# One f32 load tile and two bf16 tiles in the weight preparation, and fillers one step later

**Profile.** One profiled execution on the slowest core, in us unless ns is written; L12 is line 12 of the kernel. 1 busy time (PEld: TensorE's weight loads), 2 busy tenths in 40 slices (PEclk: granted clock), 3 DMA queues, 4 the chain that ended last, 5 costly groups with the idle time before them and its releaser, 6 DMA issues.

```text
span 2371.9 us, 28615 instructions; the slowest of 8 cores (2338.8 to 2371.9 us)
## 1 busy us (share of the span) xinstructions
PE 1699.1 (72%) x8793; PEld 623.4 (26%) x8793; DVE 665.3 (28%) x1515; ACT 1499.9 (63%) x1821; POOL 166.5 (7%) x324
## 2 busy tenths in 40 slices
PE   1358988888888645657775588888888884477773
PEld 1232322322223221123332132322322222122221
DVE  3441111122223242124554211111111113213554
ACT  3337777777777634636663477877787773385554
POOL 0000001010000100000000000010010100000000
PEclk9757777999999867878887699999999896699887
DMA  3330000001111031114554200000000002302443
GB/s 115 125 98 11 13 12 18 12 19 37 44 33 50 17 110 63 40 60 162 176 182 150 71 13 16 13 18 15 15 17 13 18 12 75 93 12 95 158 162 134
DMA packets 51590, 148.04 MB, mean 62 GB/s; under 512 B 14193, under 2 KB 15857, under 8 KB 51442
## 3 DMA queue, kind: packets, MB, share of 16 engines
q1 hardware_dynamic: 31986, 91.41, 12.5%
q0 software_dynamic: 19456, 54.81, 6.7%
HBM read 108.17 MB, written 33.82 MB: 60 GB/s over the span
## 4 chain that ended last, share of the span: by engine, by line
PE 50%; ACT 20%; issue 13%; DVE 11%; DMA 6%; ACTq 1%; DVEq 0%; SPq 0%; POOL 0%; POOLq 0%
PE psS L499 11%; ACT pt L511 10%; PE psO L522 5%; PE psM L522 5%; PE psO L528 4%; PE psM L528 4%; PE psM L423 4%; PE psM L454 3%; PE psO L423 3%; PE psO L454 3%; PE psS L664 2%; ACT fbuf L541 2%; PE psS L736 2%; DMA rbsb<-rrd 2%; PE psO L262 2%
## 5 line engine op out<-in xcount | busy, mean ns | idle before, releaser
L511 ACT ACTIVATE pt<-psS 128x1024 bf16<-128x1024 f32 x1024 | 1030.4, 1023 | 515.8 <-PE psS L505 420.2
L505 PE MATMUL psS<-qf,kf 64*128 64x512 bf16 x1024 | 432.4, 423 | 0.0
L499 PE MATMUL psS<-qf,kf 64*128 64x512 bf16 x1024 | 432.2, 422 | 0.0
L522 PE MATMUL psO<-pt,vp 128*65 128x512 bf16 x512 | 216.2, 422 | 103.3 <-ACT pt L511 100.4
L522 PE MATMUL psM<-pt,vp 128*65 128x512 bf16 x512 | 213.9, 418 | 101.5 <-ACT pt L511 99.6
L262 PE MATMUL psO<-idn_s,wc 128*128 128x128 bf16 x464 | 60.8, 304 | 233.5 <-DVE wc L249 139.4
L499 PEld LDWEIGHTS psS<-qf,kf 64*128 64x128 bf16 x1024 | 95.6, 94 | 484.0 <-issue 484.0
L736 PE MATMUL psS<-slotB,lnxt 128*128 128x512 bf16 x512 | 160.8, 485 | 82.1 <-ACT lnxt L367 80.8
L528 PE MATMUL psO<-pt,vp 128*65 128x512 bf16 x512 | 216.5, 423 | 0.0
L528 PE MATMUL psM<-pt,vp 128*65 128x512 bf16 x512 | 213.0, 416 | 0.0
L664 PE MATMUL psS<-slotA,aofm 128*128 128x512 bf16 x512 | 129.3, 398 | 16.7 <-ACT psS L687 11.5
(11 more groups left out here) (114 smaller groups left out, 1875.6 us busy)
## 6 DMA issues: line engine op xcount, KB each, us to landing
xt<-x SPq DMA_DIRECT2D x64, 512.0 KB, 4.4
rbsb<-rrd POOLq DMA_DIRECT2D x128, 128.0 KB, 2.9
xp<-xt POOLq DMA_DIRECT2D x32, 512.0 KB, 3.4
xt<-xp SPq DMA_DIRECT2D x32, 512.0 KB, 4.0
out<-xt POOLq DMA_DIRECT2D x32, 512.0 KB, 2.9
wraw<-wu SPq DMA_DIRECT2D x16, 512.0 KB, 3.9
wraw<-wf SPq DMA_DIRECT2D x16, 512.0 KB, 3.9
fbuf<-x SPq DMA_DIRECT2D x16, 512.0 KB, 5.7
```

What stands on the lines that cost most here:

```text
L499: p.op("pe", lambda e: e.matmul(psS[sp][:, 0:512], kf[par][0:64, kc * 128:(kc + 1) * 128], qf[par][0:64, q0:q0 + 512], start=True, stop=Tr ...
L505: p.op("pe", lambda e: e.matmul(psS[sp][:, 512:1024], kf[par][64:128, kc * 128:(kc + 1) * 128], qf[par][64:128, q0:q0 + 512], start=True, ...
L511: p.op("act", lambda e: e.activation(pt[sp][:, :], psS[sp][:, :], AF.Exp, scale=SCALE), reads=[PSS[sp]], writes=[f"pt{sp}"], tag=f"u{uidx} ...
L522: p.op("pe", lambda e: e.matmul(psA[0:65, 0:512], vp[par][:, kc * 130:kc * 130 + 65], pt[sp][:, 0:512], start=(kc == 0), stop=(kc == KCN - 1),
```

**Starting point.**

- time, median of 2 runs: 2356.93 us (2356.46 to 2357.39)
- the profiled execution: 2373.43 us, span of its slowest core 2371.9 us
- TensorE matmuls busy: 1699.1 us (72%)
- ScalarE busy: 1499.9 us (63%)
- VectorE busy: 665.3 us (28%)
- transposes of weight blocks (L262): 60.8 us busy, 233.5 us idle just before them, 139.4 of it until the cast L249
- exponentials (L511): 1030.4 us busy, 515.8 us idle just before them

**Task.**

```python
def attn(x, Wk, Wq, Wv, Wu, bu):          # 16 heads of 64
    keys    = x @ jnp.triu(Wk).T
    queries = x @ jnp.tril(Wq).T
    values  = x @ Wv.T
    att = softmax(queries @ keys^T * 0.125)   # per head
    return (att @ values) @ Wu.T + bu
def ffn(x, weight, disha):
    pooled = x.reshape(*x.shape[:-1], 16, 64).sum(axis=-2)
    return x @ weight.T + pooled @ disha

x = x + layernorm(attn(layernorm(x), Wk, Wq, Wv, Wu, bu))   # x: (16, 2048, 1024) f32
x = x + layernorm(ffn(layernorm(x), weight, disha))
```

**Change tried.** Before, two f32 load tiles (wraw0, wraw1) take turns and all blocks are cast into one bf16 tile (wc2). After it there is one f32 tile, wraw0, and two bf16 tiles, wc2 and wc2b, take turns. FILL_START goes from 7 to 8. The small preparation for the second entry's first heads keeps wraw0 and wc2.

```diff
-    wraw = [sb("wraw0", [128, D], F32), sb("wraw1", [128, D], F32)]
-    wc2 = sb("wc2", [128, D], BF16)
+    wraw = [sb("wraw0", [128, D], F32)] * 2
+    wcp = [sb("wc2", [128, D], BF16), sb("wc2b", [128, D], BF16)]
+    wc2 = wcp[0]
...
-                wr = wraw[(fb + widx) % 2]
-                wrk = f"wraw{(fb + widx) % 2}"
+                wi = (fb + widx) % 2
+                wc = wcp[wi]
+                wck = f"wc2{wi}"
+                wr = wraw[0]
                 p.dma("sync", lambda e: e.dma_start(
                     wr[:, lo * 128:hi * 128],
                     wd[fb * 128:(fb + 1) * 128, lo * 128:hi * 128]),
-                    writes=[wrk], tag=f"{tagp}_ld{fb}")
+                    writes=["wraw0"], tag=f"{tagp}_ld{fb}")
                 p.op("dve", lambda e: e.tensor_copy(
-                    wc2[:, lo * 128:hi * 128], wr[:, lo * 128:hi * 128]),
-                    reads=[wrk], writes=["wc2"], tag=f"{tagp}_c{fb}")
+                    wc[:, lo * 128:hi * 128], wr[:, lo * 128:hi * 128]),
+                    reads=["wraw0"], writes=[wck], tag=f"{tagp}_c{fb}")
...
                 for dc in range(lo, hi):
                     p.op("pe", lambda e, dc=dc: e.matmul(
                         psO[:, dc * 128:(dc + 1) * 128],
-                        wc2[:, dc * 128:(dc + 1) * 128],
+                        wc[:, dc * 128:(dc + 1) * 128],
                         idn[:], start=True, stop=True),
-                        reads=["wc2", "idn"], writes=["psO"],
+                        reads=[wck, "idn"], writes=["psO"],
                         tag=f"{tagp}_t{fb}_{dc}")
...
-        FILL_START = 7
+        FILL_START = 8
```

More of the change, by code:

```diff
@@ L257, in th @@
                     p.op("dve", lambda e: e.tensor_mul(
-                        wc2[:, fb * 128:(fb + 1) * 128],
-                        wc2[:, fb * 128:(fb + 1) * 128], mkt[0][:, 0:128]),
-                        reads=["mkt0", "wc2"], writes=["wc2"], tag=f"{tagp}_m{fb}")
+                        wc[:, fb * 128:(fb + 1) * 128],
+                        wc[:, fb * 128:(fb + 1) * 128], mkt[0][:, 0:128]),
+                        reads=["mkt0", wck], writes=[wck], tag=f"{tagp}_m{fb}")
                 for dc in range(lo, hi):
@@ L290, in th @@
                 wc2[:, 0:ndc * 128], wraw[0][:, 0:ndc * 128]),
-                reads=["wraw0"], writes=["wc2"], tag=f"{tagp}_c")
+                reads=["wraw0"], writes=["wc20"], tag=f"{tagp}_c")
             if mask_d is not None:
@@ L297, in th @@
                     wc2[:, 0:128], wc2[:, 0:128], mkt[0][:, 0:128]),
-                    reads=["mkt0", "wc2"], writes=["wc2"], tag=f"{tagp}_m")
+                    reads=["mkt0", "wc20"], writes=["wc20"], tag=f"{tagp}_m")
             for dc in range(ndc):
@@ L303, in th @@
                     idn[:], start=True, stop=True),
-                    reads=["wc2", "idn"], writes=["psO"], tag=f"{tagp}_t{dc}")
+                    reads=["wc20", "idn"], writes=["psO"], tag=f"{tagp}_t{dc}")
             p.op("dve", lambda e: e.tensor_copy(
```

**Outcome.** New time over old: 1.0338, so slower.

| | before | after |
|---|---|---|
| time, median | 2355.76 us (10 runs) | 2437.07 us (11 runs) |
| ratio, with 95% interval | | 1.0338 [1.0303, 1.0374] |
| span of each core in the profiled execution | 2338.8 to 2371.9 us | 2416.3 to 2437.8 us |
| median core of that execution | 2347.1 us | 2421.5 us |
| ScalarE busy / VectorE busy | 1499.9 / 665.3 us | 1501.3 / 668.5 us |

The kernel is 81.3 us slower, about 3.4%. The ratio and its interval are taken over the fast executions alone, because in a few (2470.6 and 2517.92 us after the change) the cores of one die were slower at a lower granted clock, while the medians are over all. The engines do the same work: ScalarE and VectorE are busy for as long as before, and TensorE's matmuls for 1675.1 us where they took 1699.1. What is new is waiting. First, lines of the page after. They answer to the table of before, and the last to the earlier trace rows.

A forecast was written before the change was run, and what follows sets the result against it. The prediction took the weight blocks' chain, where neither TensorE nor ScalarE has other work to hide behind, as nearly all on the path setting the end: 42 + 20 + 15 + 3 = 80 us, likeliest 2437 us, range 2405 to 2466.

The forecast's parts named there:

- the lost prefetch: Weight blocks: with one f32 tile a load waits for the previous cast; full-block cycle 4.7 us in place of 3.08.
- The runs of blocks between attention units: Runs of 4, 8 and 4 weight blocks per batch: 13 directly following blocks at +1.6 us, 42 us in all.
- The first stage: Three blocks share a step: 2.5 us a step net of the wait saved, eight steps, 20 us slower.
- The masked blocks at the first entry's end: 16 masked blocks at the end of the first batch: 1 us each, counted as 15 us slower.
- The second bf16 tile: Buys nothing between attention units; can help only in the first stage, where a cast waits 0.95 us for transposes, eight times.
- The fillers one step later: Projection fillers in the attention units: starting one step later packs them denser into each unit, +3 us.
- The strongest way to the other side: Loads alone on an idle queue land in some 2.5 us, cycles grow 0.3 us or less, first-stage waits return: 2365 us.

**Why the prediction was right.**

It forecast 2437 us, 80 us more than before; the kernel took 2437.07 us against 2355.76.

**The main cause is the lost prefetch.** With one f32 load tile a weight block's load can start only when the cast of the block before has read the tile, and its whole landing time becomes part of each block's cycle on TensorE's path. Reducing the load tiles from two to one, with everything else as before, gave 2437.57 us, a ratio of 1.0342 [1.0316, 1.0367]; the full change gave 1.0338 [1.0303, 1.0374]. Casts waited 17.2 us for loads before and 109.6 us after. And with the loads of two weights cut to half their bytes the changed kernel took 2406.93 us, 30 us less, as the landing went from 3.8 to 2.8 us and the cycle from 4.78 to 3.72.

**The runs of blocks between attention units: forecast +42 us, measured +44.4.** The reckoning was a cycle of 4.7 us (cast, landing, issue) in place of 3.08, for 13 blocks in each of two entries. The run of eight shows 4.78 us, and the stretches of the two entries that hold these blocks grew by 21.6 and 22.8 us in the median core. It held because nothing else ran there. Here is the stretch from the first to the last cast of the run, before and after: its length, the busy time of TensorE's matmuls, its weight loads, VectorE, ScalarE and GpSimd with their counts, the granted TensorE clock, the DMA share and the GB/s.

```profile
869.44:891.04 21.60, 7.07 (x56) 5.40 (x56) 12.76 (x15) 0.00 (x0) 0.52 (x1) 0.50 0.62 185
...
877.10:910.56 33.46, 7.08 (x56) 5.42 (x56) 13.42 (x16) 0.00 (x0) 0.52 (x1) 0.50 0.41 124
```

TensorE does 56 transposes in both and ScalarE nothing at all: the exponentials of the next unit need products that TensorE has behind the transposes in its own order. So each microsecond that a block takes longer goes into the total.

**The first stage: forecast +20 us, measured +18.8.** The forecast counted 2.5 us for each of eight steps, and the casts show just that: from first to third cast the eight steps together took 44.9 us before and 64.9 after (sum of the medians of the 8 cores), 2.5 us a step. The second cast came 13.2 us later behind the first in all, the third 6.9 us later behind the second. Both loads stand in the chain now.

**The masked blocks at the first entry's end: forecast +15 us, measured +11.5.** From the first to the last of their 16 casts it was 40.4 us before and 51.9 after (median of 8 cores). The count of 1 us a block was a little high: most took 0.6 to 1.8 us longer each, but the four cycles around the smallest blocks 0.1 to 0.5. A load of 64 KB lands in under 2 us, and there the cast or its mask multiplication often waits for the mask transfer (1.92 us in one such block after the change). The stretch around the 16 blocks grew by 7.5 us only. The other 4 us lie in the part ahead of them, from the last attention unit to the first of these casts, where no weight block stands: it took 278.6 us in the profiled execution of the kernel before and 273.6 to 275.9 in the five other kernels. As the kernels without the single load tile show the lower value too, this looks like a matter of that one execution and not of the change.

**The second bf16 tile: forecast nothing between the units, and by itself it did nothing that can be told from zero.** Between the units VectorE evacuates a block before it casts the next, so the tile is free by then. In the first stage ScalarE evacuates and the tile does remove eight waits, 8.1 us, but the third cast of each step then waits for its load in their place. With this tile alone the kernel took 2353.25 us against 2354.81, ratio 0.9982 [0.9963, 1.0002]. Next to the single load tile it may give some 6 us back, 3 of them up to the end of unit 0 (220.2 against 223.3 us with one bf16 tile). That is an estimate, which no run tested alone.

**The fillers one step later: forecast +3 us, measured about +5.** Alone they gave 2359.76 us against 2354.81, ratio 1.003 [0.9996, 1.0064], which by itself does not exclude zero. But the attention units 1 to 26 of both entries (counted from 0), which hold no weight block, together took 1194.2 to 1195.4 us in the median core of three kernels with FILL_START 7, and 1198.7 to 1200.4 in three with FILL_START 8. The forecast gave no reckoning for this term; its sign was right.

**The strongest way to the other side did not occur.** It was that loads with the queue to themselves land in some 2.5 us, so that a cycle grows by 0.3 us or less. After the change the full loads in the runs of blocks landed in 3.8 us, against 3.9 before. In the runs of blocks the queue had hardly been shared before either: one load was issued 3.1 us behind the other, so the two overlapped for some 0.8 us. Where a load had followed closer the landing did fall: 448 KB of Wk took 7.5 us before, when in the first stage it went out 1.2 us behind a load of Wv and 0.7 us behind a tile of x, and 3.7 us after (median of two loads each).

**What the sum leaves.** In the two profiled executions the span of the median core rose by 74.4 us; the time, which is that of the slowest core, rose by 81.3. Most of the difference is the profiled execution of before, which was a long one, 2373.43 us. Over all executions with their cores on record the median core took 2344.3 us before (19, made beside the experiments) and 2422.7 after (12), a rise of 78.4. The remaining 3 us are the distance from the median to the slowest core, which grew. Part of the closeness of 2437 to 2437.07 is luck: 15 us for the masked blocks was 4 us too much, the runs of blocks and the fillers were 2 us too little each, and the forecast said nothing of that distance.

**What to carry to other kernels.**

A tile that a transfer fills and one instruction empties is a prefetch slot, and taking away the second one adds, to each use, the landing time less the work that already lay between two uses: here 1.7 us for a full block in a run, and 3.4% of the kernel from 72 blocks. Before a second buffer is moved down the chain, look at which wait is there: the view of a tile's waits had 8.1 us to win at the bf16 tile, and the second load tile was what kept 92 us of waits away. And where engines run in program order, an instruction between two uses (here the evacuation ahead of the next cast) may already free the buffer, so that doubling it changes nothing.

When a change has several parts, equal totals do not show that the small parts are nothing. With one load tile alone the kernel took 2437.57 us and with all three edits 2437.07, yet the later fillers cost about 5 us in the latter. Stretches that only one part can touch (here the 26 units without weight blocks) show a cost that the whole time is too noisy for.

**What the runs showed of the hardware.**

The time to landing grew with the bytes even with one weight load in flight. The firmest pair is 2.8 us for 256 KB (the changed kernel with halved loads) and 3.8 us for 512 KB (the changed kernel), medians of 16 loads for each of two weights. For smaller loads each row is the median of two or three: after the change 1.7 and 1.8 us for 64 KB, 2.0 and 2.1 for 128 KB, 2.8 and 2.9 for 256 KB. Full loads elsewhere took longer: in the same kernel the eight of Wv had a median of 4.0 us and the three of Wk 6.4 us. These page lines of the kernel after show the small ones (KB each, median us to landing):

```profile
wraw<-wk SPq DMA_DIRECT2D x2, 256.0 KB, 2.9
wraw<-wk SPq DMA_DIRECT2D x2, 128.0 KB, 2.0
wraw<-wk SPq DMA_DIRECT2D x2, 64.0 KB, 1.7
```

The Trainium skill, page "DMA: Bandwidth & Descriptors", section "Anatomy of one DMA — SWDGE (gpsimd) path", gives a fit for transfers issued from GpSimd of 2.0 us plus the bytes at 436 GB/s; as an estimate by that page, 512 KB would take 3.2 us and 64 KB 2.15 us. These loads are issued by SyncE, and the trace differs in both directions, 3.8 and 1.7 us, so the measured times decide: with all 8 cores at work, a smaller fixed part and a steeper slope.
